# A third batch of a masked graph layer taken as rows, its x weighed in turns seven and eight

## The edit

Batch 5 (B - 3) is taken as rows too: groups 10 and 11. Its x is loaded right after that of batch 4, ahead of batch 4's adjacency, where it had followed that adjacency. It is transposed in turn 7, copied by ScalarE and weighed in turn 8; VectorE puts z into SBUF, and GpSimd splits that z in place of x. Two copies of h on ScalarE and two projections on TensorE go. At the end GpSimd normalises four units of batch 6 where it had two, and ScalarE four where it had six; VectorE's reciprocal for the first set of the last batch comes earlier.

```diff
--- before.py
+++ after.py
@@ -90,8 +90,10 @@
 
     LAST = len(groups) - 5
 
-    ROWS = LAST - 2
-    Z_BATCHES = (B - 1, B - 2)
+    ROWS = LAST - 4
+
+    EARLY_TURN = 2 * (B - 4) - 1
+    Z_BATCHES = (B - 1, B - 2, B - 3)
 
     def last_group_of(b):
         return max(g.index for g in groups if g.b == b)
@@ -177,7 +179,9 @@
 
         h_all = sb("h_all", [P, 4, GU * P], FP32)
 
-        x_t = [h_all[:, n, :] for n in (2, 3, 0, 1)]
+        x_t = [h_all[:, n, :] for n in (2, 3, 0, 1, 2, 3)]
+
+        z_sb = h_all[:, 2:4, :].rearrange("p h (n d) -> p (h n) d", d=D)
         rows = x_sb
         stats = sb("stats", [P, J, 6], FP32)
         moments = sb("moments", [P, B, J, 2], FP32)
@@ -219,7 +223,7 @@
 
         def half_of_z(half):
 
-            return (rows_bank(1), spare[:, :, :], y_ps[:, :, :], other[:, :, :])[half]
+            return (rows_bank(1), spare[:, :, :], y_ps[:, :, :], other[:, :, :], spare[:, :, :], other[:, :, :])[half]
 
         def z_of(part, half):
             b, js = Z_BATCHES[half // 2], slice(half % 2 * HALF, (half % 2 + 1) * HALF)
@@ -250,6 +254,7 @@
         s_rm = sem("row_maxima_ready")
         s_turned, s_kept = sem("halves_of_last_two_x_transposed"), sem("halves_of_last_two_x_t_kept")
         s_xbz = sem("last_two_xb_ready")
+        s_zs = sem("halves_of_last_but_two_z_in_sb")
         s_z, s_zh, s_zl = sem("halves_of_z_ready"), sem("halves_of_z_hi_ready"), sem("halves_of_z_lo_ready")
         s_zm = sem("row_maxima_of_z_ready")
         s_high = sem("second_units_masked_by_act")
@@ -424,8 +429,10 @@
             for b in range(EARLY, B):
                 for k in range(PAIRS):
                     load_adj(b, k)
-                    if k == PAIRS - 1 and b + 1 < B - 2:
+                    if k == PAIRS - 1 and b + 1 < B - 3:
                         load_x(b + 1)
+                    if k == PAIRS - 1 and b + 1 == B - 4:
+                        load_x(B - 3)
 
             for r in sets:
                 sp.wait_ge(s_norm, r.index + 1)
@@ -446,18 +453,24 @@
             pool.wait_ge(s_ident, 1)
             nc.gpsimd.tensor_copy(whole_ident[:, :], ident[:, :]).then_inc(s_whole, 1)
 
+            def source(b):
+                return z_sb if b == B - 3 else x_sb[:, b]
+
             def split_hi(b):
-                pool.wait_ge(s_x[b], 16)
+                if b == B - 3:
+                    pool.wait_ge(s_zs, 2)
+                else:
+                    pool.wait_ge(s_x[b], 16)
                 if b >= 2:
                     pool.wait_ge(s_prod, last_group_of(b - 2) + 1)
                     pool.wait_ge(s_rm, b - 1)
-                nc.gpsimd.tensor_copy(x_hi[:, b % 2], x_sb[:, b]).then_inc(s_hi, 1)
+                nc.gpsimd.tensor_copy(x_hi[:, b % 2], source(b)).then_inc(s_hi, 1)
 
             def split_lo(b):
                 pool.wait_ge(s_hi, b + 1)
                 if b >= 2:
                     pool.wait_ge(s_prod, last_group_of(b - 2) + 1)
-                nc.gpsimd.tensor_tensor(x_lo[:, b % 2], x_sb[:, b], x_hi[:, b % 2],
+                nc.gpsimd.tensor_tensor(x_lo[:, b % 2], source(b), x_hi[:, b % 2],
                                         ALU.subtract).then_inc(s_lo, 1)
 
             def add_bias(b):
@@ -528,7 +541,7 @@
                     normalise(sets[b - 1], sets[b - 1].units)
             full, ra, rb = sets[B - 2:]
             roots(full)
-            normalise(full, full.units[:2])
+            normalise(full, full.units[:4])
             roots(ra)
             normalise(ra, ra.units[:2])
             normalise(rb, rb.units[:1])
@@ -584,6 +597,10 @@
                                                 bias=shift[:, r.b, u:u + 1], scale=rstd[:, r.b, u:u + 1])
                 return last
 
+            def keep_half(half):
+                act.wait_ge(s_turned, half + 1)
+                nc.scalar.activation(x_t[half].rearrange("p (n d) -> p n d", d=D), half_of_z(half), ACT.Copy).then_inc(s_kept, 1)
+
             def split_z(half):
                 act.wait_ge(s_z, half + 1)
                 nc.scalar.activation(z_of(z_hi, half), half_of_z(half), ACT.Copy,
@@ -593,7 +610,7 @@
 
 
                 act.wait_ge(s_mask, masks_before(u))
-                act.wait_ge(s_prod, group_of(B - 3, u) + 1)
+                act.wait_ge(s_y, group_of(B - 3, u) + 1)
                 nc.scalar.activation(mask_t[:, (B - 1) % 2, :, u * P:(u + 1) * P],
                                      ids_t[bank_of(turn_of(B - 1, u))][:, :, :].bitcast(UINT16), ACT.Relu,
                                      scale=HIGH_SLOPE, bias=high_offset[:, 0:1]).then_inc(s_high, 1)
@@ -614,6 +631,9 @@
             split_z(2)
             check(0, 3)
             for g in groups[1:LAST]:
+                if g.index == EARLY_TURN + 1:
+                    keep_half(4)
+                    keep_half(5)
                 if g.index <= ROWS:
                     copy_h(groups[g.index - 1])
                 if g.index == 1:
@@ -630,9 +650,8 @@
             mask_second(c.units[1])
             mask_second(d.first)
             root(ra)
-            normalise(full, full.units[4:])
+            normalise(full, full.units[4:]).then_inc(s_aside, 1)
             root(rb)
-            normalise(full, full.units[2:4]).then_inc(s_aside, 1)
             normalise(ra, ra.units[2:]).then_inc(s_aside, 1)
             normalise(rb, rb.units[1:2]).then_inc(s_aside, 1)
             second_pass(act, second_act)
@@ -724,11 +743,18 @@
             def rows_of_unit(g, u):
                 if u == g.first:
 
-                    if g.index < LAST:
+                    if g.index < ROWS + 2:
                         pe.wait_ge(s_h, g.index - 1)
+                    elif g.index < LAST:
+                        pe.wait_ge(s_sum, g.index - 1)
                     elif g.place < 3:
-                        pe.wait_ge(s_sum, ROWS + g.place)
-                pe.wait_ge(s_zl, 4)
+                        pe.wait_ge(s_sum, LAST - 2 + g.place)
+                if g.b == B - 3:
+                    pe.wait_ge(s_lo, g.b + 1)
+                    parts = x_hi[:, g.b % 2], x_lo[:, g.b % 2]
+                else:
+                    pe.wait_ge(s_zl, 4)
+                    parts = z_hi[:, g.b - (B - 2)], z_lo[:, g.b - (B - 2)]
                 if g.b < B - 1 or u < 5:
                     pe.wait_ge(s_mask, unit_no(g.b, u) + 1)
                 elif u % 2 == 0:
@@ -737,11 +763,10 @@
 
                     pe.wait_ge(s_high, (u - 3) // 2)
                 for j in range(J):
-                    for part in (z_hi, z_lo):
+                    for n, part in enumerate(parts):
                         last = nc.tensor.matmul(y_of(g)[:, u - g.first, :], mask_t[:, g.b % 2, j, u * P:(u + 1) * P],
-                                                part[:, g.b - (B - 2), j, :],
-                                                start=(j == 0 and part is z_hi and g.place < 3),
-                                                stop=(j == J - 1 and part is z_lo))
+                                                part[:, j, :], start=(j == 0 and n == 0 and (g.index < LAST or g.place < 3)),
+                                                stop=(j == J - 1 and n == 1))
                 if u == g.units[-1]:
                     last.then_inc(s_y, 1)
 
@@ -802,8 +827,15 @@
             for g in groups[1:ROWS]:
                 n = groups[g.index + 1]
                 step_by_two(g, g.units[:2], g.b, g.units[2] // 2)
+                if g.index == EARLY_TURN:
+                    transpose_half(4)
+                    transpose_half(5)
                 project(groups[g.index - 1])
+                if g.index == EARLY_TURN + 1:
+                    weigh_half(4)
                 step_by_two(g, g.units[2:], n.b, n.first // 2)
+                if g.index == EARLY_TURN + 1:
+                    weigh_half(5)
             for g in groups[ROWS:LAST]:
                 n = groups[g.index + 1]
                 transpose_pair(g.b, g.units[2] // 2)
@@ -852,6 +884,11 @@
                 nc.vector.scalar_tensor_tensor(out=z_of(z_lo, half), in0=half_of_z(half), scalar=0.5, in1=z_of(z_hi, half),
                                                op0=ALU.mult, op1=ALU.subtract).then_inc(s_zl, 1)
 
+            def keep_z(half):
+                dve.wait_ge(s_z, half + 1)
+                nc.vector.tensor_scalar(x_t[half].rearrange("p (n d) -> p n d", d=D), half_of_z(half), 0.5, None,
+                                        ALU.mult).then_inc(s_zs, 1)
+
             def row_maxima_of_z(n):
                 b = Z_BATCHES[n]
                 dve.wait_ge(s_zh, 2 * n + 2)
@@ -862,7 +899,8 @@
                 turn = turn_of(b, u)
                 dve.wait_ge(s_tr, turn + 1)
                 if b >= 2:
-                    dve.wait_ge(s_prod, group_of(b - 2, u) + 1)
+                    of = group_of(b - 2, u)
+                    dve.wait_ge(s_prod if of < ROWS else s_y, of + 1)
 
                 bit = 8 * (u % 2) if packed(b, u // 2) else 0
```

(8 more changed lines are left out.)

## The program it belongs to

```python
rel_ids = arange(1, 5)
masks = (adj[None] == rel_ids[:, None, None, None])       # r b n m
h = einsum('rbnm,bmd->rbnd', masks, x)
y = einsum('rbnd,rdo->bno', h, weight) + bias             # weight 4 x 128 x 128
x = x + y
out = (x - mean(x)) / sqrt(var(x) + 1e-5)                 # over the last axis
```

## Baseline

| | |
|---|---|
| median of 3 runs | 109.86 us (109.48 to 110.02) |
| profiled execution, own time | 109.88 us |
| its span | 108.1 us |
| granted TensorE clock, mean | 0.995 |
| TensorE busy | 98.2 us (91%) |
| VectorE busy | 85.1 us (79%) |
| ScalarE busy | 85.0 us (79%) |
| GpSimd busy | 70.3 us (65%) |
| bytes moved by DMA | 42.23 MB, mean 391 GB/s |

### One profiled run, no edit

The page is one execution under the profiler, slowest core; times in us unless marked ns, Lnnn a source line. Parts: engine busy times, 40 slices in busy tenths (PEclk is TensorE's granted clock), DMA queues, the critical chain, the costliest instruction groups (busy, mean ns, idle before and its releaser), DMA issues.

```text
span 108.1 us, 3122 instructions
## 1 busy us (share of the span) xinstructions
PE 98.2 (91%) x1142; PEld 91.5 (85%) x1142; DVE 85.1 (79%) x254; ACT 85.0 (79%) x104; POOL 70.3 (65%) x134
## 2 busy tenths in 40 slices
PE   5937999999998999999999999999999999999700
PEld 5925999998897989998999899989999999999600
DVE  1024769456999999999998899689979699998960
ACT  0442787999996999699969996999697999867870
POOL 3000399796039989998999799979238604955650
PEclk9999999999999999999999999999999999999997
DMA  3999999999999999999999999999999999999136
GB/s 47 346 415 418 417 418 434 430 421 418 421 437 427 418 418 421 433 430 417 417 427 433 415 421 427 430 430 427 409 427 424 430 421 426 406 415 374 73 141 256
DMA packets 7794, 42.23 MB, mean 391 GB/s; under 512 B 865, under 2 KB 994, under 8 KB 4194
## 3 DMA queue, kind: packets, MB, share of 16 engines
q1 hardware_dynamic: 7344, 40.44, 90.3%
q10 hardware_dynamic: 434, 1.57, 3.7%
HBM read 37.81 MB, written 4.19 MB: 389 GB/s over the span
## 4 chain that ended last, share of the span: by engine, by line
PE 74%; DVE 11%; DMA 8%; ACT 2%; issue 1%; SPq 1%; DVEq 0%
PE h_ps L687 33%; PE ids_t L665 12%; PE y_ps L700 9%; PE h_ps L741 8%; DMA adj_sb<-adj 8%; PE ids_t L656 3%; DVE mask_t L868 3%; DVE row_max L843 2%; DVE x_sb L878 2%; ACT x_sb L583 2%; PE y_ps L741 2%; DVE stats L884 2%; PE spare L720 1%; PE h_ps L720 1%; PE other L720 1%
## 5 line engine op out<-in xcount | busy, mean ns | idle before, releaser
L548 ACT ACTIVATE bytes_of<-adj_sb,offset 128x2048 fp8e4<-128x2048 int32 x32 | 64.1, 2003 | 5.9 <-DMA adj_sb<-adj 5.4
L868 DVE TENSOR_SCALAR mask_t<-ids_t 128x1024 uint16<-128x1024 uint16 x62 | 40.0, 680 | 12.1 <-PE ids_t L656 10.9
L687 PE MATMUL h_ps<-mask_t,x_hi 128*128 128x256 bf16 (+1 forms) x200 | 25.1, 269 | 0.8 <-DVE mask_t L868 0.8
L687 PE MATMUL h_ps<-mask_t,x_lo 128*128 128x256 bf16 (+1 forms) x200 | 25.3, 269 | 0.2 <-DVE x_lo L939 0.2
L513 POOL TENSOR_SCALAR x_sb<-x_sb,rstd,shift 128x128 f32<-128x128 f32 x53 | 22.9, 448 | 0.9
L466 POOL TENSOR_TENSOR x_sb<-x_sb,bias_sb 128x1024 f32<-128x1024 f32 x6 | 14.3, 2375 | 11.1 <-ACT bias_sb L609 10.7
L687 PEld LDWEIGHTS h_ps<-mask_t,x_lo 128*128 128x128 f16 x200 | 18.9, 98 | 2.5 <-DVE x_lo L939 0.4
L687 PEld LDWEIGHTS h_ps<-mask_t,x_hi 128*128 128x128 f16 x200 | 18.0, 98 | 2.9 <-DVE mask_t L868 1.3
L665 PE MATMUL ids_t<-ident,bytes_of 128*128 128x128 bf16 x224 | 18.9, 227 | 0.0
L665 PEld LDWEIGHTS ids_t<-ident,bytes_of 128*128 128x128 bf16 x224 | 16.9, 148 | 1.4 <-ACT bytes_of L548 0.8
L884 DVE BATCH_NORM_STATS2 stats<-x_sb 128x6 f32<-128x128 f32 x62 | 13.5, 279 | 0.0
(11 more groups left out here) (102 smaller groups left out, 108.4 us busy)
## 6 DMA issues: line engine op xcount, KB each, us to landing
adj_sb<-adj SPq DMA_DIRECT2D x28, 1024.0 KB, 24.4
adj_sb<-adj SPq DMA_DIRECT2D x8, 512.0 KB, 10.4
out<-x_sb SPq DMA_DIRECT2D x7, 512.0 KB, 21.2
x_sb<-x SPq DMA_DIRECT2D x5, 512.0 KB, 23.7
x_sb<-x ACTq DMA_DIRECT2D x3, 512.0 KB, 7.7
out<-x_sb SPq DMA_DIRECT2D x2, 256.0 KB, 2.6
w_sb<-weight SPq DMA_DIRECT2D x1, 64.0 KB, 6.5
bias_row<-bias ACTq DMA_DIRECT2D x1, 0.5 KB
```

The costliest lines, as they stand in the source:

```text
L548: nc.scalar.activation(bytes_of[:, at % ROOM].rearrange("p n t -> p t n"), adj_sb[:, slot, 2 * k:2 * k + 2, :], ACT.Square, scale=SLOPE, b ...
L687: last = nc.tensor.matmul(h_ps[g.bank][:, to], part[:, g.b % 2, j, :], mask_t[:, g.b % 2, j, cols], start=(j == 0 and part is x_hi), stop= ...
L868: nc.vector.tensor_scalar(mask_t[:, b % 2, :, u * P:(u + 1) * P].bitcast(UINT16), ids_t[bank_of(turn)][:, :, :].bitcast(UINT16), 1 << bit, ...
```

## A guess before measuring

TensorE's work in order was taken as the bound: net +1.0 us, partly absorbed to 0.6 to 1.0 us, less a tail gain of 0 to 0.3 us, sums to +0.8 us, 110.7 us; 8 times in 10 between 109.8 and 111.6 us.

## On the chip

The edit cost 0.55% of the run time.

The changed kernel takes 110.33 us (median of 15 runs, 110.05 to 110.60) against 109.77 us before in the same comparison: a ratio of 1.0055, with a 95% interval of 1.0044 to 1.0066, so 0.56 us slower.

A forecast was written before the change was run, and what follows sets the result against it.

The forecast's parts named there:

- Products and rows cost TensorE nearly the same: Batch 5's pairs on TensorE: two units 1.75 us as products, 1.79 us as rows; about 0.16 us more over four pairs.
- Two projections of 0.89 us go, two weighings of 0.89 us come: TensorE: projections save 1.78 us in turns eleven and twelve; weighings add 2 x 0.89 us in turns seven and eight.
- Two transposed halves of x at 0.44 us each are added work: TensorE, turns seven and eight: with the two weighings they add 2.66 us, in a net of +1.0 us.
- The late adjacency only eats the slack: Batch 5's x, about 1.2 us, delays batch 4's adjacency, using slack of turns seven and eight; 0.35 us left to absorb.
- The forecast for this shift: TensorE was to reach the end rows 0.6 to 1.0 us later.
- ScalarE's two copies for the weighings are covered by TensorE's longer turn: Turn eight: the two copies of 0.6 us on ScalarE were expected to hide behind TensorE's longer turn.
- The new split of the end rows gives 0 to 0.3 us, because GpSimd then ends where ScalarE did: Tail: ScalarE loses two normalisations, 0.8 us; GpSimd takes two more, 0.88 us; gain 0 to 0.3 us.
- way to the other side: Early work vanishes into slack; late 1.78 us and part of tail saved: 109.0 us; faster by over 0.5%: 0.14.

## Afterwards

### Why the kernel became slower by 0.56 us, and which steps of the prediction held

The main cause is the order of loads. To weigh the x of batch 5 in turn eight, it must be loaded ahead of batch 4's adjacency. The large loads are one stream that hardly rests (406 to 437 GB/s in the slices of before from 5 to 97 us), and the checks in turns seven to ten mostly wait some 0.2 us for it. So 0.5 MB ahead moves the first check of batch 4, in which ScalarE packs the adjacency for TensorE's transpose, from 56.05 to 57.27 us. The old kernel with this order alone took 110.62 us against 109.79 us, 0.83 us more; TensorE got 1.01 us late, made up 0.35 us at the first pairs of batch 5, and stayed 0.67 us late. The Trainium skill, page "DMA: Bandwidth & Descriptors", section "Queues, rings and completion order", says that descriptors on each DMA engine are consumed in ring order; the shift of 1.22 us in the trace agrees, since 0.52 MB at 425 GB/s is 1.23 us.

Part of the loss was given back at the end. With the old split of the end normalisations put back into the changed kernel it took 110.99 us, 1.20 us more than before. The new split takes 0.66 us of that off again, in the last stores.

The point forecast was 110.7 us, with 0.8 us lost; 110.33 us and 0.56 us were measured. Point by point:

- *Products and rows cost TensorE nearly the same.* True: two units take 1.75 us as products and 1.79 us as rows in the changed kernel too, 0.16 us more over four pairs.
- *Two projections of 0.89 us go, two weighings of 0.89 us come.* True, and the weighings count nearly in full, so the two cancel. With three quarters of the weighings and of the new transposes left out the kernel was 1.16 us faster than the changed one, where the left-out weighings alone are 1.33 us.
- *Two transposed halves of x at 0.44 us each are added work.* This term failed: of 0.88 us nothing counted. TensorE did them while it would have waited for the late adjacency. With the load order alone TensorE idles 1.23 us ahead of the first transpose of batch 4, and with the transposes 0.25 us. That transpose follows the start of its check by 2.15 us without them (57.09 and 59.24 us, load order alone) and with them (57.27 and 59.42 us).
- *The late adjacency only eats the slack.* This is the step that had the cause the wrong way round: the prediction charged TensorE's work and let the load order merely remove the room for it. The load order costs 0.67 us by itself (0.83 us in the timing), and the transposes hide in it. With the load order alone the second pair of group 12 comes at 87.12 us, in the changed kernel at 87.53 us, 1.08 us after the kernel before. Of the 0.41 us between the two, 0.16 us are the rows, and 0.25 us are there already at the products of batch 4's first pair (62.62 against 62.37 us), since in that profile all is some 0.3 us ahead from 52 us on. The forecast for this shift was 0.6 to 1.0 us, so 1.08 us is just outside it.
- *ScalarE's two copies for the weighings are covered by TensorE's longer turn.* True: they start at 61.77 and 62.24 us, and the first weighing follows the projection ahead of it without a gap (64.37 and 65.26 us).
- *The new split of the end rows gives 0 to 0.3 us, because GpSimd then ends where ScalarE did.* The engines were foreseen rightly (computing ends 1.08 us later, exactly TensorE's shift), but the gain was sought in the wrong place and mis-sized. It is 0.53 us in the old kernel with nothing but the new split (109.26 us), and 0.66 us when the split is undone in the changed kernel (110.99 us). In the old split ScalarE finished the last two units of batch 6 after its last root, and the store of that batch waited for them; the DMA was idle from 103 to 104 us, and then 1 MB was left to store as computing ended. With the new split that store is nearly over by then. Holding it back in the changed kernel, with all computing as it was, cost 1.35 us (111.70 us), more than the split gives, as the hold put the store later than the old split had.

So 1.08 us lost ahead of the end rows and some 0.5 us won in the last stores make the 0.56 us. That the total came near the forecast is in part luck. Both halves were larger than the ranges given for them, the loss (0.6 to 1.0 us) as well as the gain (0 to 0.3 us), and they offset each other; and the transposes charged at 0.88 us stood in for the late adjacency, which made TensorE 1.01 us late by itself. The forecast of 0.8 us is also the middle of the shift alone: with the middle of the gain, 0.15 us, taken off it would have been 0.65 us.

The prediction's way to the other side was that the early work vanishes into slack. It was wrong for all but the transposes, and those hid in the wait that the load order made, not in slack that was there: the waits left after turn eight were 0.35 us. No run has the added work with batch 4's adjacency on time, so what the transposes would cost then is not shown.

### What to carry to other kernels

When work is moved to an earlier place, first ask what data it needs and what in the same load stream it pushes back; in this kernel, whose loads hardly pause, that cost 0.67 us of TensorE's time while the transposes that came with it cost nothing. Time TensorE's chain at one landmark in every variant, and the terms can be read off one by one, to within what a whole profile is shifted (0.3 us in one case here). At the end of a kernel, look at which store is held by the last small piece of work: moving that piece paid 0.53 us here although computing as a whole ended only 0.05 us sooner.

### What the runs showed of the hardware

The span ends well behind the last normalisation, and by the same time in three kernels with the new split. With that split alone the last normalisation ends at 104.71 us and the span at 107.5 us; in the changed kernel it is 105.84 and 108.6 us, and with a quarter of the new transposes and weighings 104.62 and 107.4 us, 2.8 us each time. The last 0.5 MB of stores is an estimated 1.2 to 1.5 us of that, at the 340 to 400 GB/s of the stretches above. The page "DMA: Bandwidth & Descriptors" of the Trainium skill, section "Anatomy of one DMA — SWDGE (gpsimd) path", has about 2 us per DMA that doesn't depend on its size, for DMAs issued from GpSimd. These stores are issued from SyncE; 2.8 us less 1.2 to 1.5 us leaves an estimated 1.3 to 1.6 us here, with the end of the program in it. No run took this lag apart.
